# The tail of an attention and mixture-of-experts kernel: expert rows added partly in PSUM, GpSimd's sums timed, stores held behind the last load

## The chip, the cores and the metric

One core of a Trainium2 chip. The metric is the device time of one execution in microseconds (us); for the kernel before, the median of three runs is 376.15 us (375.78 to 376.67). Every time below is counted from the start of the profiled span.

## What is computed

A pre-norm transformer block on x of 8 batches x 512 tokens x 256 features, in float32: attention with a residual, then a mixture of 16 experts (two for each token) plus a shared expert, with a residual again.

```python
x = x + attn(layernorm(x))                       # per batch: softmax(q k^T) / 16 @ v
xf = layernorm(x)
shared = silu(xf @ Sg) * (xf @ Su) @ Sd          # Sg, Su 256x256, Sd 256x256
probs = softmax(xf @ Wr);  topk_p, topk_i = top_k(probs, 2)
routed = sum over the 2 chosen experts e of  topk_p * ( silu(xf @ Wg[e]) * (xf @ Wu[e]) @ Wd[e] )
out = x + routed + shared
```

For the tail of the kernel what matters is the last line: each output row is the residual, plus the shared expert's row, plus **two expert rows** that come from different experts and were written to DRAM (`y_by_token`) by indirect DMAs.

## The kernel before

**Stages.** Attention runs over the eight batches (up to about 200 us); then 20 "quads" of four 128-row expert tiles run, which scatter their results to `y_by_token` by DMAs of GpSimd; the shared expert (names beginning with `d_`) for batches 0 and 1 is done between the two, and for batches 2 to 7 in the tail, from about 320 us on. All products are made of three float32r products (high by high, high by low, low by high).

**Order.** Each engine has its own instruction stream, written by hand, and runs it strictly in order; engines meet through counting semaphores only (`wait_ge(S[...], n)`). There is no planner.

**The tail on TensorE.** For b = 3 to 7: `d_gu(b, 0)`, `d_gu(b, 1)` (gate and up products of one half f of the hidden features, into a pair of PSUM banks `hidden_banks(b, f)`, three pairs in turn in banks 0 to 5), then `d_dn(b - 1)` (the down product: 24 matmuls, into `down_banks` = banks 6 and 7, the same pair for every b from 1 to 6). Last comes `d_dn(7)`, into banks 2 to 5, a quarter of the rows in each. `d_dn(b)` waits for `dhl` (both halves of batch b's low part written) and, for b = 3 to 6, for `dsum >= b` (VectorE has emptied banks 6 and 7 of batch b - 1). `d_gu(b, f)` waits for the `dhl` of three halves earlier.

**Between the products, for each (b, f):** ScalarE applies Silu to the gate bank (`d_silu`, L812), VectorE multiplies it by the up bank and writes the product over the gate bank (`d_mul`, L1124, counted in `dhm`), ScalarE copies the high part to SBUF (`hi`, L674), and VectorE subtracts to get the low part (`lo`, L896, counted in `dhl`). ScalarE runs `d_silu(b, 0)`, `d_silu(b, 1)`, then `d_h(b)`.

**The additions.** The residual rows of a batch are loaded to SBUF in `res[b]`. `add_shared(b)` (L1137) adds banks 6 and 7 to `res[b]` in two VectorE instructions and counts `dsum`. The expert rows are loaded by SP's queue into `y[0][:, b]` and `y[1][:, b]`, 512 KB each (L507, `y_in{b}`). GpSimd adds `y[1]` to `y[0]` for all eight batches, each as soon as it has landed (L662, `y_summed`), and last adds the sum of batch 7 to `res[7]` (L666, `y_last`). VectorE adds the sums of batches 0 to 6 to `res[b]` (`add_experts`, L1278, `y_added`), at the places given by the dictionary `behind`: batches 0 and 1 behind the hidden work of batch 4, 2 and 3 behind 5, 4 behind 6, batch 5 between the two `d_mul` of batch 7, and batch 6 behind `d_h(7)`. At the very end VectorE adds the four quarters of `d_dn(7)` to `res[7]` (L1302), and each quarter is stored by its own DMA (L352), two from SP, two from ScalarE.

**SP's queue.** It issues y of batches 0 to 3, the input `x2T` of batch 6 (L384), y of 4 and 5, `x2T` of batch 7, y of 6 and 7, and then the stores of batches 0 to 6 in order (`store_final`, L514), each when its `y_added` and `dsum` counts are there.

Of the kernel before, what the change touches and what calls it, by code (L numbers as in the profile page):

```python
# [41 lines left out]
def block_kernel(nc, x_in, wq_in, wk_in, wv_in, wr_in, wg_in, wu_in, wd_in, sg_in, su_in, sd_in, out):  # L42
    B, N, D = x_in.shape
# [4 lines left out]
    FK = FS // P  # L48
    K = 2
# [4 lines left out]
    EARLY = 2  # L54
# [23 lines left out]
    with ExitStack() as ctx:  # L78
# [3 lines left out]
        def sem(name):  # L82
            return ctx.enter_context(nc.semaphore(name))
# [11 lines left out]
        def place(area, key, name, shape, dt=F32):  # L95
            size = 4
            for n in shape[1:]:
                size *= n
            at = places.get(key, 0)
            places[key] = at + size  # L100
            assert at + size <= (ATTN_BYTES if area is attn_area else LATE_BYTES), name
            start = attn_start if area is attn_area else late_start
            return nc.alloc_sbuf_tensor_at(name, shape, dt, offset=start + at)
# [81 lines left out]
        y = [place(attn_area, "D", "y0", [P, B, NT, D]), place(late_area, "D late", "y1", [P, B, NT, D])]  # L185
# [11 lines left out]
        res = [res_parts[k][:, j, :, :] for k, j in ((0, 0), (0, 1), (2, 0), (2, 1), (0, 2), (0, 3), (1, 0), (1, 1))]  # L197
# [67 lines left out]
        def q_banks(i):  # L265
# [14 lines left out]
            cx_in0 cx_in1 cx_in2 ct cxh cxl cgu cs chm cth chh chl cdn cyr c_out0 c_out1 cbest cdest cgate  # L280
            seen_step front_known xn2_half dx_in3 dx_in4 dx_in5 dx_in6 dx_in7 dgu dsi dhm dhh dhl ddn dsum
            res_in0 res_in1 res_in2 res_in3 res_in4 res_in5 res_in6 res_in7
            y_in0 y_in1 y_in2 y_in3 y_in4 y_in5 y_in6 y_in7 y_added y_summed y_last last_added out_done""".split()
        S = {n: sem(n) for n in names}

        block = ctx.enter_context(nc.Block())
# [28 lines left out]
        def down_banks(b):  # L315
            return bank[4:6] if b == 0 else bank[6:8]
# [42 lines left out]
        def _(sp):  # L359
# [148 lines left out]
                        .then_inc(S[f"y_in{b}"], 16)  # L508

            def store_final(b):  # L510
                sp.wait_ge(S["y_added"], b + 1)
                if b >= EARLY:
                    sp.wait_ge(S["dsum"], b + 1)
                sp.dma_start(out_v[ORDER[b]], res[b].rearrange("p j d -> p (j d)")).then_inc(S["out_done"], 16)  # L514

# [11 lines left out]
            load_x2T(7)  # L527
            load_y(B // 2 + 2)
            load_y(B // 2 + 3)
            for b in range(B - 1):  # L530
                store_final(b)
            for j in range(0, NT, 2):
                store_last_rows(sp, j)
# [4 lines left out]
        def _(pool):  # L538
            g = nc.gpsimd

            def hold(name, n):

                pool.wait_ge(S[name], n)
                pool.nop(nofuse=True)
# [111 lines left out]

            quads(pool, scatter_outputs)

            for b in range(B):
                pool.wait_ge(S[f"y_in{b}"], 32)  # L660
                rows = [y[k][:, b, :, :].rearrange("p j d -> p (j d)") for k in range(K)]
                g.tensor_tensor(rows[0], rows[0], rows[1], ALU.add).then_inc(S["y_summed"], 1)  # L662
            hold("y_summed", B)
            pool.wait_ge(S[f"res_in{B - 1}"], 16)
            last_rows = res[B - 1].rearrange("p j d -> p (j d)")
            g.tensor_tensor(last_rows, last_rows, rows[0], ALU.add).then_inc(S["y_last"], 1)  # L666


        @block.scalar
# [218 lines left out]
        def _(dve):  # L888
            v_ = nc.vector

            def hold(name, n):
                dve.wait_ge(S[name], n)
                dve.nop(nofuse=True)
# [178 lines left out]
            for j in second:  # L1072
                last = v_.tensor_scalar(xn[:, j, :], x[:, 0, j, :], rstd[0][:, j:j + 1], shift[0][:, j:j + 1],
                                        ALU.mult, ALU.add)
# [57 lines left out]
            def add_shared(b, to):  # L1132

                for m in range(2):
                    dve.wait_ge(S["ddn"], 2 * b + m + 1)
                    rows = to[:, 2 * m:2 * m + 2, :].rearrange("p j d -> p (j d)")
                    last = v_.tensor_tensor(rows, down_banks(b)[m][:, :], rows, ALU.add)  # L1137
                last.then_inc(S["dsum"], 1)
# [16 lines left out]
            for j in range(NT // 2, NT):  # L1155
                last = v_.tensor_scalar(xn2[1][:, j, 0:D], x[:, B - 1, j, :], rstd[1][:, j:j + 1], shift[1][:, j:j + 1],
                                        ALU.mult, ALU.add)
# [110 lines left out]
            add_early(1)  # L1268
            quads(dve, c_step)

            def add_experts(b):

                dve.wait_ge(S["y_summed"], b + 1)
                dve.wait_ge(S[f"res_in{b}"], 16)
                if b < B - 2:
                    dve.wait_ge(S["dsum"], b + 1)
                rows = res[b].rearrange("p j d -> p (j d)")
                v_.tensor_tensor(rows, rows, y[0][:, b, :, :].rearrange("p j d -> p (j d)"), ALU.add)\  # L1278
                    .then_inc(S["y_added"], 1)


            behind = {4: [0, 1], 5: [2, 3], 6: [4]}
            for b in range(EARLY, B):
                d_mul(b, 0)
                if b == B - 1:
                    add_experts(B - 3)
                d_mul(b, 1)
                d_h(b)
                if b == B - 1:
                    add_experts(B - 2)  # L1290
                    dve.wait_ge(S["y_added"], B - 1)
                if b > EARLY:
                    dve.wait_ge(S[f"res_in{b - 1}"], 16)
                    add_shared(b - 1, res[b - 1])
                for other in behind.get(b, ()):
                    add_experts(other)


            dve.wait_ge(S["y_last"], 1)
# [400 lines left out]
```

## Time and profile before

| | |
|---|---|
| time, median of three runs | 376.15 us (375.78 to 376.67) |
| the profiled execution | 378.38 us; its span 376.6 us |
| PE busy | 367.5 us, 98% |
| VectorE busy | 270.2 us, 72% |
| GpSimd busy | 224.2 us, 60% |
| ScalarE busy | 223.5 us, 59% |
| DMA | 86.93 MB, mean 231 GB/s |

The profile lists for each engine the time in which it worked (PE is TensorE, DVE is VectorE, ACT is ScalarE, POOL is GpSimd, SP only issues DMAs). The span is the time from the first to the last event of one execution; the execution's own time lies 1.8 us above it, and the median of the runs 0.45 us below it. The chain that ended last is the profile's own reconstruction, followed back from the last instruction, at each step to what released it. In a timeline an instruction's start, its length and, in brackets, the idle time of its engine before it are given. Starts of neighbours on VectorE overlap by about 0.08 us, so two instructions of 0.68 us last 1.28 us together.

### The profile page before, as it was taken

What the parts mean: (1) busy time and instruction counts of PE and PEld (TensorE: products, weight loads), DVE (VectorE), ACT (ScalarE), POOL (GpSimd) and SP (SyncE); (2) the same over time, 40 slices, a digit from 0 to 9 for tenths busy, and PEclk for the clock granted to TensorE, in tenths of its full rate; (3) what the DMA queues carried; (4) which work ended last, traced back from release to release, by engine and by line L of the source; (5) the groups of instructions that cost most, each with busy time, mean ns of one, the idle gap of its engine ahead of it and who ended that gap; (6) DMA issues with size and microseconds to landing.
All of it is one profiled execution on the core that took longest, in us unless ns stands there. A gap on an engine that the chain in (4) does not pass through costs nothing. (4 is left out here: it accounts for less than half of the span.)

```text
span 376.6 us, 8701 instructions
## 1 busy us (share of the span) xinstructions
PE 367.5 (98%) x2672; PEld 337.1 (90%) x2673; DVE 270.2 (72%) x774; ACT 223.5 (59%) x465; POOL 224.2 (60%) x255
## 2 busy tenths in 40 slices
PE   7999999999999999999999999999999999999994
PEld 7889898898989889898878999999999999888874
DVE  5877687978879788876686956555555554349996
ACT  3774957749384774927455566676677666422220
POOL 4102415766677676746867757766766777628580
PEclk9999999999999999999999999999999999999998
DMA  6998991532707144773677979665565595779974
GB/s 209 395 310 244 299 395 70 214 152 82 284 14 295 56 192 174 293 295 116 201 250 251 305 225 312 206 201 165 164 203 165 172 327 180 255 268 414 414 300 167
DMA packets 44561, 86.93 MB, mean 231 GB/s; under 512 B 6633, under 2 KB 31342, under 8 KB 42736
## 3 DMA queue, kind: packets, MB, share of 16 engines
q1 hardware_dynamic: 36560, 68.02, 52.8%
q0 software_dynamic: 6864, 16.93, 11.9%
q10 hardware_dynamic: 1104, 1.58, 1.2%
q8 instruction: 17, 0.28, 0.3%
q14 instruction: 16, 0.13, 0.1%
HBM read 48.19 MB, written 42.40 MB: 241 GB/s over the span
## 5 line engine op out<-in xcount | busy, mean ns | idle before, releaser
L653 POOL DMA_INDIRECT y_by_token<-cy,dest x79 | 77.8, 985 | 33.4 <-issue 18.8
L607 POOL DMA_INDIRECT rows_by_expert<-xn,slot x64 | 63.0, 984 | 21.8 <-issue 20.9
L690 ACT ACTIVATE xn<-x,shift,rstd 128x256 f32 (+1 forms) x58 | 30.2, 592 | 36.5 <-POOL shift L588 36.3
L1318 PE MATMUL bank<-we_hi,cxT_hi 128*128 (+1 forms) x158 | 46.2, 292 | 0.3 <-DVE cxT_lo L896 0.3
L1318 PE MATMUL bank<-we_hi,cxT_lo 128*128 (+1 forms) x158 | 44.5, 281 | 0.0
L1318 PE MATMUL bank<-we_lo,cxT_hi 128*128 (+1 forms) x158 | 44.4, 281 | 0.0
L580 POOL TENSOR_SCALAR var_eps<-mean_var 128x4 f32<-128x4 f32 x14 | 3.2, 227 | 51.7 <-DVE mean_var L916 51.5
L896 DVE TENSOR_TENSOR chT_lo<-bank,chT_hi 128x512 fp32r<-128x512 f32 (+1 forms) x20 | 13.7, 684 | 27.7 <-ACT chT_hi L674 27.7
L859 ACT ACTIVATE cy<-bank,gate 128x256 f32<-128x256 f32 x79 | 31.0, 475 | 3.6 <-PE bank L1318 1.0
L843 ACT ACTIVATE csilu<-bank 128x256 f32<-128x256 f32 (+1 forms) x40 | 15.2, 382 | 29.3 <-PE bank L1318 29.3
L1318 PE MATMUL bank<-v_hi,pT_hi 128*128 128x256 f32 x112 | 32.3, 288 | 0.0
L1318 PE MATMUL bank<-v_lo,pT_hi 128*128 128x256 f32 x112 | 31.6, 283 | 0.0
L1318 PE MATMUL bank<-v_hi,pT_lo 128*128 128x256 f32 x112 | 31.6, 283 | 0.0
L1318 PEld LDWEIGHTS bank<-we_hi,cxT_hi 128*128 128x128 f32 x158 | 29.7, 188 | 0.6 <-DVE cxT_lo L896 0.5
L1318 PEld LDWEIGHTS bank<-we_lo,cxT_hi 128*128 128x128 f32 x158 | 29.8, 189 | 0.0
L1318 PEld LDWEIGHTS bank<-we_hi,cxT_lo 128*128 128x128 f32 x158 | 29.7, 188 | 0.0
L922 DVE TENSOR_REDUCE neg_max<-bank 128x1 f32<-128x512 f32 x32 | 21.6, 689 | 10.6 <-PE bank L1318 10.5
L662 POOL TENSOR_TENSOR y<-y,y 128x1024 f32<-128x1024 f32 x8 | 20.0, 2500 | 14.9 <-DMA y<-y_by_token 14.8
L896 DVE TENSOR_TENSOR cxT_lo<-bank,cxT_hi 128x512 fp32r<-128x512 f32 x40 | 25.8, 686 | 4.0 <-ACT cxT_hi L674 3.9
L812 ACT ACTIVATE dh<-bank 128x512 f32<-128x512 f32 x14 | 8.4, 598 | 29.6 <-PE bank L1318 29.6
L1318 PE MATMUL bank<-xT_hi,q_hi 128*128 128x512 f32 x64 | 25.5, 398 | 0.0
L622 POOL TENSOR_TENSOR we_lo<-we_raw,we_hi_part 128x1536 f32 (+1 forms) x7 | 24.5, 3499 | 0.9 <-issue 0.9
(259 smaller groups left out, 1211.3 us busy)
## 6 DMA issues: line engine op xcount, KB each, us to landing
cx<-rows_by_expert SPq DMA_DIRECT2D x80, 130.0 KB
y<-y_by_token SPq DMA_DIRECT2D x16, 512.0 KB, 11.3
we_hi_dram<-we_hi_part SPq DMA_DIRECT2D x7, 768.0 KB, 5.4
x_dram<-x SPq DMA_DIRECT2D x8, 512.0 KB, 3.1
x<-in_L_attn_x SPq DMA_DIRECT2D x7, 512.0 KB, 7.8
x2T_dram<-x2T_a SPq DMA_DIRECT2D x3, 1024.0 KB
we_hi<-we_hi_dram SPq DMA_DIRECT2D x1, 3072.0 KB, 10.9
rows_by_expert<-pads SPq DMA_DIRECT2D x1, 2080.0 KB
```

The lines of the kernel that those rows point to most:

```text
L580: g.tensor_scalar(var_eps[k][:, :], mean_var[k][:, :, 1], EPS, None, ALU.add).then_inc(S[pm], 1)
L607: g.indirect_dma_start(rows_by_expert, bass.IndirectOffsetOnAxis(ap=slot[par][:, c:c + 1], axis=0), xn2[par][:, c % NT, :], None).then_inc ...
L622: g.tensor_tensor(we_lo[:, cols], we_raw[:, cols], part.bitcast(F32), ALU.subtract)\
L653: g.indirect_dma_start(y_by_token, bass.IndirectOffsetOnAxis(ap=dest[m][:, s:s + 1], axis=0), cy[m % 2][:, s, :], None, bounds_check=2 * T ...
L662: g.tensor_tensor(rows[0], rows[0], rows[1], ALU.add).then_inc(S["y_summed"], 1)
L690: last = a.activation(dst[:, j, 0:D], src, ACT.Identity, bias=shift[k][:, j:j + 1], scale=rstd[k][:, j:j + 1])
L812: a.activation(silu_of(b)[:, f, :], hidden_banks(b, f)[0][:, :], ACT.Silu).then_inc(S["dsi"], 1)
L843: a.activation(csilu[:, 2 * h:2 * h + n, :], bank[2 + h][:, :].rearrange("p (s c f) -> p s c f", s=2, c=2)[:, 0:n, 0, :], ACT.Silu).then_i ...
L859: a.activation(cy[m % 2][:, s, :], bank[6 + s // 2][:, s % 2 * D:(s % 2 + 1) * D], ACT.Copy, scale=gate[m][:, s:s + 1]).then_inc(S["cyr"], 1)
L896: return v_.tensor_tensor(dst, src, hi_half.bitcast(F32), ALU.subtract).then_inc(S[done], 1)
L922: v_.tensor_reduce(neg_max[:, n:n + 1], bank[n][:, :], AX, ALU.max, negate=True)\
L1318: last = t_.matmul(dst, l, r, start=(n == 0), stop=(n == 3 * len(terms) - 1))
```

## The change

The additions of the tail are given to the engines anew; TensorE's and ScalarE's streams stay as they are.

- GpSimd: sums the two expert rows of batches 0, 1, 3, 6 and 7 only (five in place of eight). It adds the sum of batch 0 to `res[0]` itself right after it is made. It waits for `dhm >= 12` (both `d_mul` of batch 5 done) before the sum of batch 3, and for `dhm >= 14` (both of batch 6) before that of batch 6. The sums of 7 and the addition to `res[7]` stay last.
- VectorE: batches 1, 3 and 6 get one addition of the sum each, as before. Batch 2 gets its two expert rows in two additions, `y_half` and `y_added`. Batches 4 and 5 get them in PSUM: `add_in_banks` adds `y[0]` and then `y[1]` to banks 6 and 7 in place (four instructions of 128x512), and then the banks to `res[b]` (two, as in `add_shared`).
- VectorE's order: see the end of the diff. The addition of batch 6 stands between the two `d_mul` of batch 7, and nothing but its `add_shared` is left behind `d_h(7)`.
- SP: all stores wait until both expert rows of batch 7 have landed; then they go in the order 0, 1, 2, 4, 3, 5, 6.

```diff
             def store_final(b):
-                sp.wait_ge(S["y_added"], b + 1)
-                if b >= EARLY:
+                if b == 0:
+                    sp.wait_ge(S["y_first"], 1)
+                elif b in (1, 2, 3, 6):
+                    sp.wait_ge(S["y_added"], [1, 2, 3, 6].index(b) + 1)
+                if b >= 4:
                     sp.wait_ge(S["dsum"], b + 1)
...
-            for b in range(B - 1):
+            sp.wait_ge(S[f"y_in{B - 1}"], 32)
+            for b in [0, 1, 2, 4, 3, 5, 6]:
                 store_final(b)
...
+            sum_rows(0)
+            pool.wait_ge(S["dsum"], 1)
+            add_sum(0, 1, "y_first")
+            sum_rows(1)
+            pool.wait_ge(S["dhm"], FK * 6)
+            sum_rows(3)
+            pool.wait_ge(S["dhm"], FK * 7)
+            sum_rows(6)
+            sum_rows(7)
+            add_sum(7, 5, "y_last")
...
+            def add_first(b):
+                dve.wait_ge(S[f"y_in{b}"], 32)
+                dve.wait_ge(S["dsum"], b + 1)
+                add_rows(b, 0, "y_half")
+
+            def add_second(b):
+                dve.wait_ge(S["y_half"], 1)
+                add_rows(b, 1, "y_added")
+
+            def add_in_banks(b, turn):
+
+                dve.wait_ge(S[f"y_in{b}"], 32)
+                for k in range(K):
+                    for m in range(2):
+                        if k == 0:
+                            dve.wait_ge(S["ddn"], 2 * b + m + 1)
+                        else:
+                            dve.wait_ge(S["y_banked"], 4 * turn + m + 1)
+                        v_.tensor_tensor(down_banks(b)[m][:, :],
+                                         y[k][:, b, 2 * m:2 * m + 2, :].rearrange("p j d -> p (j d)"),
+                                         down_banks(b)[m][:, :], ALU.add).then_inc(S["y_banked"], 1)
+                dve.wait_ge(S[f"res_in{b}"], 16)
+                for m in range(2):
+                    dve.wait_ge(S["y_banked"], 4 * turn + 3 + m)
+                    rows = res[b][:, 2 * m:2 * m + 2, :].rearrange("p j d -> p (j d)")
+                    last = v_.tensor_tensor(rows, down_banks(b)[m][:, :], rows, ALU.add)
+                last.then_inc(S["dsum"], 1)
...
+            def hidden(b, between=None):
                 d_mul(b, 0)
-                if b == B - 1:
-                    add_experts(B - 3)
+                if between:
+                    between()
                 d_mul(b, 1)
                 d_h(b)
-                if b == B - 1:
-                    add_experts(B - 2)
-                    dve.wait_ge(S["y_added"], B - 1)
-                if b > EARLY:
-                    dve.wait_ge(S[f"res_in{b - 1}"], 16)
-                    add_shared(b - 1, res[b - 1])
-                for other in behind.get(b, ()):
-                    add_experts(other)
+
+            hidden(2)
+            hidden(3)
+            shared_rows(2)
+            hidden(4)
+            shared_rows(3)
+            add_summed(1, 2)
+            add_first(2)
+            hidden(5, lambda: add_second(2))
+            add_in_banks(4, 0)
+            hidden(6, lambda: add_summed(3, 3))
+            add_in_banks(5, 1)
+            hidden(7, lambda: add_summed(6, 4))
+            dve.wait_ge(S["y_added"], 4)
+            shared_rows(6)
```

## Rows read from the trace of the kernel before

**Rows 1.** The page, part 1: busy time, share of the span, instructions.

```profile
PE 367.5 (98%) x2672; PEld 337.1 (90%) x2673; DVE 270.2 (72%) x774; ACT 223.5 (59%) x465; POOL 224.2 (60%) x255
```

**Rows 2.** Waits of PE over the span: total us, times, longest.

```profile
PE bank L1318 <- DVE dh_lo L896: 2.9, 1, 2.9
PE bank L1425 <- POOL minus_half L551: 1.3, 1, 1.3
```

**Rows 3.** The chain that ended last, its end: start us, us, what.

```profile
367.24 0.62 DVE bank L1124
...
369.25 4.54 PE bank L1318 x24
...
373.82 0.43 DVE res_late L1302
```

**Rows 4.** Timeline of PE: start us, us, then line, operation, tiles.

```profile
355.08 0.28 PE L1318 MATMUL bank<-sd_hi,dh_hi 128*128 128x256 f32 x1
...
363.50 0.28 PE L1318 MATMUL bank<-sd_hi,dh_hi_even 128*128 128x256 f32 x1
...
366.12 0.28 PE L1318 MATMUL bank<-sd_hi,dh_lo_even 128*128 128x256 f32 x1
369.25 0.38 PE L1318 MATMUL bank<-sd_hi,dh_hi 128*128 128x256 f32 x1 [2.86 <-DVE dh_lo L896]
...
370.59 0.42 PE L1318 MATMUL bank<-sd_lo,dh_hi 128*128 128x256 f32 x1
```

**Rows 5.** Windows: engines' busy us, then granted clock, DMA share, GB/s.

```profile
361.00:362.00 1.00, 1.00 (x6) 0.81 (x5) 1.00 (x1) 0.50 (x1) 1.00 (x1) 1.00 1.01 414
...
371.00:372.00 1.00, 1.00 (x7) 1.00 (x6) 1.00 (x4) 0.00 (x0) 0.00 (x0) 0.50 0.00 0
```

**Rows 6.** Timeline of GpSimd in the tail.

```profile
336.14 2.39 POOL L662 TENSOR_TENSOR y<-y,y 128x1024 f32<-128x1024 f32 x1 [8.27 <-DMA y<-y_by_token]
...
349.54 4.96 POOL L662 TENSOR_TENSOR y<-y,y 128x1024 f32<-128x1024 f32 x2 [1.86 <-DMA y<-y_by_token]
357.66 2.40 POOL L662 TENSOR_TENSOR y<-y,y 128x1024 f32<-128x1024 f32 x1 [3.16 <-DMA y<-y_by_token]
360.43 2.39 POOL L662 TENSOR_TENSOR y<-y,y 128x1024 f32<-128x1024 f32 x1 [0.37 <-DMA y<-y_by_token]
362.96 3.20 POOL L666 TENSOR_TENSOR res_late<-res_late,y 128x1024 f32<-128x1024 f32 x1
```

**Rows 7.** Timeline of VectorE in the tail.

```profile
342.28 6.48 DVE L1278 TENSOR_TENSOR res_early<-res_early,y 128x1024 f32<-128x1024 f32 x2
...
351.29 1.28 DVE L1137 TENSOR_TENSOR res_early<-bank,res_early 128x512 f32<-128x512 f32 x2
...
355.50 1.21 DVE L1278 TENSOR_TENSOR res_middle<-res_middle,y 128x1024 f32<-128x1024 f32 x1
...
360.45 3.45 DVE L1278 TENSOR_TENSOR res_early<-res_early,y 128x1024 f32<-128x1024 f32 x1
...
364.42 2.82 DVE L1278 TENSOR_TENSOR res_early<-res_early,y 128x1024 f32<-128x1024 f32 x1
```

**Rows 8.** Timeline of ScalarE: Silu of both halves of batch 7.

```profile
360.90 0.60 ACT L812 ACTIVATE dh<-bank 128x512 f32<-128x512 f32 x1 [2.35 <-PE bank L1318]
363.70 0.60 ACT L812 ACTIVATE dh<-bank 128x512 f32<-128x512 f32 x1 [2.20 <-PE bank L1318]
```

**Rows 9.** DMA issues at 342.8, 345.4, 356.7 and 363.9: median us to landing.

```profile
y<-y_by_token SPq DMA_DIRECT2D x2, 512.0 KB, 17.5
...
out<-res_early SPq DMA_DIRECT2D x1, 512.0 KB, 15.4
...
out<-res_middle SPq DMA_DIRECT2D x1, 512.0 KB, 8.7
...
out<-res_early SPq DMA_DIRECT2D x1, 512.0 KB, 2.7
```

**Rows 10.** Lines by form, 335 to 377 us: busy us, mean ns, idle before.

```profile
L1124 DVE TENSOR_TENSOR bank<-dh,bank 128x512 f32<-128x512 f32 x8 | 5.3, 686 | 4.5 <-ACT dh L812 4.5
```

More of the change, by code:

```diff
@@ L282, in block_kernel @@
             res_in0 res_in1 res_in2 res_in3 res_in4 res_in5 res_in6 res_in7
-            y_in0 y_in1 y_in2 y_in3 y_in4 y_in5 y_in6 y_in7 y_added y_summed y_last last_added out_done""".split()
+            y_in0 y_in1 y_in2 y_in3 y_in4 y_in5 y_in6 y_in7 y_first y_added y_half y_banked y_summed y_last last_added out_done""".split()
         S = {n: sem(n) for n in names}
@@ L657, in _, with sum_rows @@
             quads(pool, scatter_outputs)
-            for b in range(B):
+            def sum_rows(b):
                 pool.wait_ge(S[f"y_in{b}"], 32)
@@ L662, in _, with add_sum @@
                 g.tensor_tensor(rows[0], rows[0], rows[1], ALU.add).then_inc(S["y_summed"], 1)
[L663 to L666, printed above, removed]
+            def add_sum(b, summed, done):
+                hold("y_summed", summed)
+                pool.wait_ge(S[f"res_in{b}"], 16)
+                rows = res[b].rearrange("p j d -> p (j d)")
+                g.tensor_tensor(rows, rows, y[0][:, b, :, :].rearrange("p j d -> p (j d)"), ALU.add)\
+                    .then_inc(S[done], 1)
+            sum_rows(0)
[8 more added lines that the diff above has]
+            add_sum(7, 5, "y_last")
         @block.scalar
@@ L1269, in _, with add_rows, add_summed @@
             quads(dve, c_step)
-            def add_experts(b):
-                dve.wait_ge(S["y_summed"], b + 1)
+            def add_rows(b, k, done):
+                rows = res[b].rearrange("p j d -> p (j d)")
+                v_.tensor_tensor(rows, rows, y[k][:, b, :, :].rearrange("p j d -> p (j d)"), ALU.add)\
+                    .then_inc(S[done], 1)
+            def add_summed(b, summed):
+                dve.wait_ge(S["y_summed"], summed)
                 dve.wait_ge(S[f"res_in{b}"], 16)
@@ L1276, in add_experts @@
                     dve.wait_ge(S["dsum"], b + 1)
[L1277 to L1283, printed above, removed]
+                add_rows(b, 0, "y_added")
+            def add_first(b):
+                dve.wait_ge(S[f"y_in{b}"], 32)
+                dve.wait_ge(S["dsum"], b + 1)
+                add_rows(b, 0, "y_half")
@@ L1284, in _, with shared_rows @@
+            def shared_rows(b):
+                dve.wait_ge(S[f"res_in{b}"], 16)
+                add_shared(b, res[b])
+            def hidden(b, between=None):
                 d_mul(b, 0)
-                if b == B - 1:
-                    add_experts(B - 3)
+                if between:
+                    between()
                 d_mul(b, 1)
                 d_h(b)
-                if b == B - 1:
-                    add_experts(B - 2)
-                    dve.wait_ge(S["y_added"], B - 1)
```

## Prediction, made before the changed kernel was run

> **What bounds the kernel now.** Begin with the busy times: TensorE works 98% of the span [rows 1]. Read the waits next: they say where the missing 2% lies. One wait of 2.9 us stands out, for VectorE's `dh_lo`, and the next is 1.3 us, near the start [rows 2]. The chain that ended last puts the 2.9 us into the tail: VectorE's multiplication `d_mul(7, 1)` at 367.24, then ScalarE's copy and VectorE's `lo`, then `d_dn(7)`, 24 matmuls from 369.25 for 4.54 us, and one addition at 373.82 [rows 3]. TensorE's timeline shows the same gap: its last matmul before it starts at 366.12, the next at 369.25 [rows 4].
>
> Look at the pitch of the matmuls on both sides. The 23 steps from 363.50 to 366.12 are 0.114 us each [rows 4]. If `d_dn(7)` kept that pitch it would take some 3.0 us to its last result (0.12 more for its first matmul, 23 x 0.114, and 0.28 for the last one), not 4.54. The matmul at 370.59 is 0.42 long, those before the gap 0.28 [rows 4]. The windows say why: the granted clock is 1.00 (2.4 GHz) at 361 and 0.50 (1.2 GHz) at 371 [rows 5]. In this trace the clock fell after a gap of 2.9 us; the gap of 1.3 us [rows 2] is not followed by such a fall. So the late restart costs 2.8 us of waiting and 1.5 us of clock, together 4.3 us, and that is what a better tail can win.
>
> **Why `d_mul(7, 1)` is late.** The Silu that it needs ended at 363.70 + 0.60 = 364.30 [rows 8]; it ran at 367.24 [rows 3]. Between them VectorE finishes two additions of summed expert rows, 3.45 us from 360.45 and 2.82 us from 364.42, though the same instruction takes 1.21 us at 355.50 [rows 7]. Lay GpSimd's rows beside them: its sum ends at 360.43 + 2.39 = 362.82, VectorE's ends at 363.90, 1.08 later; GpSimd's last addition ends at 366.16, VectorE's at 367.24, 1.08 later [rows 6, 7]. And GpSimd's own addition, issued at 362.96 while VectorE worked, takes 3.20 instead of 2.4 us [rows 6]. So an addition of two SBUF operands on one engine stands still until the other has finished its own; which of the two started first decides. VectorE's instructions with a PSUM operand aren't held: two `add_shared` at 351.29 take 1.28 us together, beside a GpSimd sum that runs from 349.54 [rows 6, 7].
>
> The Trainium skill, page "SBUF — State Buffer", section "SBUF: two separate sides", states this as an exclusive lock of a shared port pair, held for a whole instruction by whoever starts first. The rows above agree. If the two shared the port as bandwidth instead, the addition of batch 6 would take about 3.2 us wherever it overlaps, TensorE would restart about 1 us later than in the sum below, and the time would be about 373.0; I weigh that no further.
>
> **The change, step by step.** TensorE's and ScalarE's orders don't change, and TensorE has no gap in the tail before 366.2 [rows 2, 4], so its times stand as long as nobody is late. I follow VectorE and GpSimd. Up to 342.28 VectorE's work is the same. Prices: addition of 128x1024 without contention 1.21, 1.1 to the next start [rows 7]; 128x512 with a PSUM operand 0.69 [rows 10], 0.60 from start to start [rows 7]; GpSimd's addition 2.4, and 0.14 between two (362.82 to 362.96) [rows 6].
>
> - GpSimd: sum 0 at 336.14 to 338.5, its new addition to `res[0]` to 341.1 (the two take 2.4 each), sum 1 to 343.6. Its second step is moved ahead of sum 1, so VectorE, free at 342.36, waits for it 1.3 us. Behind that wait stand the additions of 1 and 2 and all of batch 5. VectorE: batch 1 at 343.7, first rows of batch 2 at 344.9, `d_mul(5, 0)` at 346.05, second rows of batch 2 to 347.8, `d_mul(5, 1)`, `lo` twice, done at about 349.9. Before, two additions from 342.28 lasted until 348.76 [rows 7] because GpSimd was summing; now it stands in the wait for `dhm` and isn't. The wait costs nothing: the sum of 3, done at 351, is wanted at 354.
> - `add_in_banks(4)` from 349.9: batch 4's rows have landed by 349.54, when GpSimd's sum of 4 began before [rows 6]. Four additions in place and two to `res`, 6 x 0.60 + 0.1: done at 353.6. `d_dn(5)` needs the banks at 355.08 [rows 4]: 1.5 us to spare. Without that cover each further 0.1 us would be paid by TensorE.
> - Then `d_mul(6, 0)`, batch 3's addition (GpSimd is waiting, so 1.1), `d_mul(6, 1)` at 355.9 (Silu of that half ends at about 355.9), `lo` done at 357.9. `add_in_banks(5)` from 357.9; `d_dn(5)`'s last result comes at some 355.08 + 24 x 0.12 + 0.16 = 358.1; done at 361.5 against 363.50, when `d_dn(6)` wants the banks [rows 4]: 2 us to spare.
> - `d_mul(7, 0)` when its Silu is done, 360.90 + 0.60 = 361.50 [rows 8]. Batch 6's addition comes up at 362.15. GpSimd does the sums of 6 and 7 exactly where it did them, 357.66 and 360.43, for both began when a load landed [rows 6]. It holds the port until 362.82, VectorE gets it next, until 363.90, and GpSimd's last addition runs behind, until 366.16, as before. Now the Silu of (7, 1) ends at 364.30: VectorE is free before it. The stall of `d_mul(7, 1)` is gone: 364.32 in place of 367.24.
> - From `d_mul` to the first matmul it took 369.25 - 367.24 = 2.01 [rows 3]; two `lo` in a row make it 2.1: TensorE restarts at 366.4, 0.2 us after its last slot. I take the clock to stay at 1.00. Last result 366.4 + 3.0 = 369.4, before 373.8. `add_shared(6)` (1.3 us) and the first quarters fit in between, `y_last` is there since 366.16.
> - From the last addition's start to the end of the span it is 376.6 - 373.82 = 2.8 us [rows 3]. 369.4 + 2.8 = 372.2.
> - **Held stores.** Loads and stores share SP's queue. The last two loads take 17.5 us and land at 360.3; the store issued at 345.4 takes 15.4 and lands at 360.8, behind them [rows 9]. So the stores waited for the loads anyway, and holding them gives the loads little: I take 0, between 0 and 1.3 us (one store of 512 KB at the 414 GB/s of the window at 361 [rows 5]; a loss has no reason, as nothing is put ahead of the loads). But 4.2 MB of output now start at 360.4: the first lands 2.7 us later (as the store at 363.9 [rows 9]), seven more follow at 1.27 each: 372.0. The last quarter's own store, issued at 369.9, would land at about the same time, so the drain and the arithmetic end nearly together. The store at 356.7 landed only at 365.4 [rows 9], a sign of one slow DMA engine: I add 0.2 and take a span of **372.4 us**.
>
> The Trainium skill, page "DMA: Bandwidth & Descriptors", section "Queues, rings and completion order", says that a queue's descriptors are consumed in order by each DMA engine while completion isn't in order of issue. The 15.4 and 17.5 us fit the first half; by the second a store could end ahead of a load, and holding would gain more, which is the third rival below.
>
> The profiled execution's own time would be 372.4 + 1.8 = 374.2. The median of the runs stood 0.45 below the span, so the predicted time is **372.0 us**.
>
> **The unknown price.** No instruction of the trace reads and writes the same PSUM bank; `d_mul` reads one and writes another at 0.69 [rows 10]. The low end is 0.60 from start to start; the high end is reading and writing one after the other, 1.2. I take 0.60, for that is what both a PSUM read and a PSUM write cost. A gain over it is excluded by the element count, which is the same.
>
> **The rivals.**
> - GpSimd wins the port. If VectorE comes to batch 6's addition after 362.96 instead of 362.15 (bank additions of 0.8 us do it), GpSimd's last addition runs 362.96 to 365.4 and VectorE's until 366.5; `d_mul(7, 1)` follows, TensorE restarts at 368.5. Span 374.3 with a full clock, 375.0 if it falls again: 373.9 to 374.6. For it speaks a margin of only 0.8 us behind a chain of twelve VectorE instructions; against it, that most of that chain is reset by waiting for Silu. Chance 17%.
> - The drain is the bound. If the slow DMA engine needs 1.4 us for each 512 KB, eight take 2.7 + 7 x 1.4 from 360.4, landing at 372.9: span 373.3, 372.9 in the runs. Chance 10%.
> - The hold does speed the loads. If batch 7's rows land over 0.65 us earlier, GpSimd's last addition starts before VectorE arrives (362.15), and with 1.0 us gained it holds the port from about 361.9 to 364.2; VectorE's ends at 365.3, TensorE restarts at 367.4: 372.9. Against it: the row of 15.4. Chance 7%.
> - **Slower:** the additions in place cost as much as a read and a write in turn. At 1.2 us each, `add_in_banks(4)` ends at 356, 0.9 after TensorE wants banks 6 and 7, `add_in_banks(5)` at 365.7, 1.3 after `d_dn(6)` wants them, and TensorE comes to `d_dn(7)` at about 369.4. Three gaps near 1 us each; if the clock falls for all of `d_dn(7)`, its pitch is twice 0.114 (1.2 GHz, [rows 4, 5]), the last result comes at 375.0, the span is 377.8 and the run takes 377.3. At full clock it decides from 1.4 us an addition. Against it: 0.69 for a PSUM read and write together [rows 10]. Chance 6%.
>
> **The numbers.** The forecast (371.3 to 372.7) has 60%, the rivals 17, 10, 7 and 6. The likeliest gives 372.0. The range 371.2 to 374.7 takes in all but the slower rival and a few per cent at each edge; it would be narrower if the lock's margin were wider. About 0.2%, 0.75 us, is what a measurement of this kernel tells from no change: faster is below 375.4. The first four cases lie there but for an edge of the first rival: faster 0.89, same 0.05, slower 0.06.
>
> **What would show it.** Right: PE's wait for `dh_lo` shrinks from 2.9 to under 0.5 us, and no window behind 369 has a clock of 0.5; `add_in_banks` has four instructions near 0.69; the additions of batches 1, 2 and 3 are near 1.2 us and only that of batch 6 is longer (about 1.7); GpSimd's last addition still takes 3.2. Wrong: a new PE wait in front of `d_dn(5)` or `d_dn(6)` (the banks), an addition of batch 6 of over 3 us (the port), SP's last stores landing over 3 us behind the last addition (the drain). The sum would fall altogether if the clock dropped without the gap.

## The result and the profile after

The changed kernel takes **375.10 us** (median of 16 runs, 374.66 to 376.22) against 376.18 for the kernel before beside it (16 runs, 375.78 to 379.74): a ratio of 0.9955, interval 0.9938 to 0.9973. It is faster by 1.1 us (0.45%), and the prediction was 4.2 us (372.0, range 371.2 to 374.7). The direction was right; the time lies above the range. The profiled execution of the changed kernel has a span of 374.0 us and took 375.81; in every listed execution of either kernel the time is 1.8 us above the span.

First the view that the forecast was made for: the waits of TensorE over the whole span of the changed kernel (us in total, times, longest).

```profile
PE bank L1483 <- POOL minus_half L555: 1.3, 1, 1.3
PE bank L1455 <- ACT wk_hi L692: 0.9, 1, 0.9
```

The wait of 2.9 us for `dh_lo` [rows 2] isn't there any more. TensorE's timeline at the same place, the end of `d_dn(6)` and the beginning and end of `d_dn(7)`:

```profile
366.90 0.28 PE L1376 MATMUL bank<-sd_hi,dh_lo_even 128*128 128x256 f32 x1
367.22 0.39 PE L1376 MATMUL bank<-sd_hi,dh_hi 128*128 128x256 f32 x1
...
370.04 0.28 PE L1376 MATMUL bank<-sd_hi,dh_lo 128*128 128x256 f32 x1
```

The gap of 2.86 us [rows 4] has become 0.2, and `d_dn(7)` ends 3.1 us after it starts, at the pitch of the full clock. In this execution the whole tail stands 0.8 us later than in the profile before (`d_dn(6)` starts at 364.29, not at 363.50), for reasons ahead of the tail; all times below are read with that.

VectorE's timeline of the changed kernel (start, us, line, tiles):

```profile
344.06 1.23 DVE L1291 TENSOR_TENSOR res_early<-res_early,y 128x1024 f32<-128x1024 f32 x1 [0.93 <-POOL y L666]
345.21 1.22 DVE L1291 TENSOR_TENSOR res_middle<-res_middle,y 128x1024 f32<-128x1024 f32 x1
...
350.26 2.48 DVE L1320 TENSOR_TENSOR bank<-y,bank 128x512 f32<-128x512 f32 x4
352.65 1.28 DVE L1327 TENSOR_TENSOR res_early<-bank,res_early 128x512 f32<-128x512 f32 x2
...
358.67 2.48 DVE L1320 TENSOR_TENSOR bank<-y,bank 128x512 f32<-128x512 f32 x4
361.05 1.28 DVE L1327 TENSOR_TENSOR res_early<-bank,res_early 128x512 f32<-128x512 f32 x2
362.32 0.70 DVE L1142 TENSOR_TENSOR bank<-dh,bank 128x512 f32<-128x512 f32 x1
362.93 1.43 DVE L1291 TENSOR_TENSOR res_late<-res_late,y 128x1024 f32<-128x1024 f32 x1
365.11 0.70 DVE L1142 TENSOR_TENSOR bank<-dh,bank 128x512 f32<-128x512 f32 x1 [0.76 <-ACT dh L830]
...
370.35 0.42 DVE L1360 TENSOR_TENSOR res_late<-bank,res_late 128x256 f32<-128x256 f32 x1 [0.28 <-PE bank L1376]
```

The four additions in place take 2.48 us together, 0.60 from start to start. The additions of 1 and 2 take 1.2 us each, where two took 6.48 [rows 7]. Only that of batch 6, at 362.93, is held for a moment, and `d_mul(7, 1)` then waits 0.76 us for its Silu: VectorE is early, no longer late. Nearly all of that is as forecast, yet from the start of the last addition to the end of the span it is 374.0 - 370.35 = 3.65 us, where it was 2.8 [rows 3]. What stands in these 3.65 us? GpSimd's timeline, and then the end of the program by engine (first and last start, us; the length in ns), of the changed kernel:

```profile
358.46 4.81 POOL L666 TENSOR_TENSOR y<-y,y 128x1024 f32<-128x1024 f32 x2 [6.99 <-DMA y<-y_by_token]
363.42 3.19 POOL L672 TENSOR_TENSOR res_late<-res_late,y 128x1024 f32<-128x1024 f32 x1
```

```profile
L78 POOLq EVENT_SEMAPHORE  x2: 17/17/17, 373.9 to 373.9; - x2
L78 POOLq DRAIN  x1: 10424/10424/10424, 363.4 to 363.4; - x1
...
L78 SPq COMPARE_BRANCH  x1: 38/38/38, 373.0 to 373.0; - x1
```

SP has seen all stores land at 373.0. But GpSimd's queue ends with a DRAIN that starts with its last addition, at 363.42, and lasts 10.42 us: until 373.84. Only then do the engines meet, and the span ends at 374.0. The same view of the kernel before shows the same DRAIN, and nobody waiting for it:

```profile
L78 POOLq EVENT_SEMAPHORE  x2: 17/17/17, 376.4 to 376.5; - x2
L78 POOLq DRAIN  x1: 10429/10429/10429, 362.9 to 362.9; - x1
...
L78 SPq COMPARE_BRANCH  x1: 38/38/38, 376.2 to 376.2; - x1
```

It ended at 373.4, under the 2.8 us of the last store. This is one part of the miss. The other part is in the times: before's profiled execution took 378.38, 2.2 us above the median of its own runs, while the changed kernel's lies 0.7 above. Was the 2.9 us wait the rule, or an accident of that one execution?

### The profile page after: what moved, and what is told of

The parts are those of the page before. It is cut to its first block, busy times and chain, and to the rows that moved or that the text cites. A ratio compares the mean times of both kernels' runs of the same rounds, so it can differ in the third digit from the quotient of the medians.

```text
span 374.0 us, 8704 instructions
## 1 busy us (share of the span) xinstructions
PE 365.9 (98%) x2672; PEld 335.2 (90%) x2673; DVE 263.3 (70%) x780; ACT 223.0 (60%) x465; POOL 218.7 (58%) x253
## 4 chain that ended last, share of the span: by engine, by line
PE 86%; DMA 5%; DVE 3%; SPq 3%; issue 1%; ACT 1%; POOL 0%; DVEq 0%; ACTq 0%
PE bank L1376 68%; PE bank L1665 4%; PE bank L1383 4%; PE bank L1552 3%; PE bank L1691 2%; SPq L345 2%; DMA rows_by_expert<-xn,slot 2%; DMA rows_by_expert<-rows_by_expert 1%; PE bank L1508 1%; PE bank L1425 1%; PE bank L1423 1%; SPq L457 1%; DMA x<-in_L_attn_x 1%; DMA cx<-rows_by_expert 1%; PE bank L1433 1%
## 5 line engine op out<-in xcount | busy, mean ns | idle before, releaser
L914 DVE TENSOR_TENSOR chT_lo<-bank,chT_hi 128x512 fp32r<-128x512 f32 (+1 forms) x20 | 13.7, 684 | 29.1 <-ACT chT_hi L692 29.1
L1376 PE MATMUL bank<-xT_hi,q_lo 128*128 128x512 f32 x64 | 24.9, 390 | 0.0
```

What stands on the lines that cost most here:

```text
L914: return v_.tensor_tensor(dst, src, hi_half.bitcast(F32), ALU.subtract).then_inc(S[done], 1)
L1376: last = t_.matmul(dst, l, r, start=(n == 0), stop=(n == 3 * len(terms) - 1))
```

## The experiments

The theories: **A**, the clock's fall made the profiled execution dear, and the held stores' backlog lengthens the end; **E**, in the kernel before, VectorE and GpSimd reach the shared port nearly together and either may win; **F**, GpSimd's DRAIN sets the end; **H**, the hold brings batch 7's rows earlier. Each kernel ran in 5 rounds beside the kernel before. Runs 1 to 4, 5 to 8 and 9 to 12 are three groups, each on a chip of its own; the median of before was 376.50, 376.51 and 376.59 in them, and 376.18 beside the changed kernel. Kernels of different groups are compared by their ratios to before.

**1. The kernel before again.**

```diff
 (no edit)
```

> The kernel before, unchanged, so that each execution's span and granted clock are listed. Theory A (the profiled execution of before was a dear one: in it the clock fell during d_dn(7), in most it doesn't fall that early): most executions have a span of about 374.4 us and a mean clock of 0.998 or more, and a span of 376.6 goes with 0.995; the median stays near 376.2. Rival B (the clock falls in every execution and the profile was dear for another reason, as a load in the expert stage): the mean clock is 0.995 in all of them, whatever the span.

376.45 us. The spans of its 12 executions are 374.3 to 374.9 in ten, and 376.6 and 377.2 in two; of the 35 runs of before in this group six are above 377.5. So before has cheap executions and, once in five or six, dear ones some 2 us longer, and the profile shown ahead was of a dear one. (No cheap execution of the unedited kernel was profiled; what one looks like is read from runs 4 and 5.) The dear ones have mean clocks of 0.994 to 0.998, the cheap ones 0.996 to 1.000: that the profiled execution was a dear one holds, that the clock made it so doesn't follow. GpSimd and VectorE in the profiled (dear) execution of this run:

```profile
360.92 2.40 POOL L662 TENSOR_TENSOR y<-y,y 128x1024 f32<-128x1024 f32 x1 [0.47 <-DMA y<-y_by_token]
363.46 3.21 POOL L666 TENSOR_TENSOR res_late<-res_late,y 128x1024 f32<-128x1024 f32 x1
```

```profile
360.99 3.41 DVE L1278 TENSOR_TENSOR res_early<-res_early,y 128x1024 f32<-128x1024 f32 x1
```

VectorE came 0.07 us behind GpSimd's sum of 7 and stood for it; in the profile of before it was 0.02 us (360.45 against 360.43, [rows 6, 7]). That is the ground of theory E.

**2. TensorE kept at work in the gap.**

```diff
+            for n in range(20):
+                t_.matmul(bank[0][:, 0:D], sd_hi[:, 0, 0:P], sd_hi[:, 1, :], start=True, stop=True)
             d_dn(B - 1)
```

> The kernel before with 20 spare matmuls into bank 0 (nobody reads it) between d_dn(6) and d_dn(7): TensorE is kept at work through the gap of 2.9 us without anything else being moved. Theory A: the clock can't fall, d_dn(7) takes 3.1 us instead of 4.5 in the profile, but the median moves by 0.3 us or less, as the clock seldom falls. Rival B: 1.5 us faster in the median (374.7).

376.25 us, ratio 0.9985 (0.9969 to 1.0002): no difference. The clock is 0.999 or 1.000 in all 12, and two are still dear (377.87 and 378.19). So the clock doesn't make an execution dear. What its fall costs a dear one is 0 to 0.6 us here, not the 1.5 us of the forecast: the two of this run have a mean of 378.03, the two of the run above 378.67, the six of before in this group 378.02. So few executions don't settle it closer.

The profiled one is dear, and the spare matmuls fit into its gap:

```profile
366.29 2.56 PE L1678 MATMUL bank<-sd_hi 128*128 128x256 f32 x20
368.93 0.39 PE L1318 MATMUL bank<-sd_hi,dh_hi 128*128 128x256 f32 x1
```

In a cheap execution they don't fit: the gap there is 0.4 to 0.8 us (runs 4 and 5), so by an estimate `d_dn(7)` starts some 1.6 to 2 us later than without them. Yet the ten cheap spans of this run are 374.1 to 374.9, those of run 1 374.3 to 374.9. By this estimate a TensorE that comes some 2 us late costs a cheap execution nothing that these times show; its end is set elsewhere.

**3. The changed kernel without the hold.**

```diff
-            sp.wait_ge(S[f"y_in{B - 1}"], 32)
             for b in [0, 1, 2, 4, 3, 5, 6]:
```

> The changed kernel without SP's wait for batch 7's rows ahead of the stores (order 0, 1, 2, 4, 3, 5, 6 kept). Theory A (the held stores drain for 0.9 us behind the arithmetic): the end of the span comes 2.8 us after the start of the last addition in place of 3.65, the loads of batch 7 land at most 0.5 us later, and the median is 0.6 to 0.9 us below the changed kernel's 375.1. Rival C (the 0.85 us at the end are the last store's own scatter): no change beyond 0.2 us. Rival D (the hold was needed): batch 7's rows land later, the last GpSimd addition and batch 6's addition meet otherwise at the port, and it is slower by up to 2 us.

375.63 us, ratio 0.9974 (0.9959 to 0.9989), where the changed kernel had 0.9955 (0.9938 to 0.9973): some 0.7 us slower, though the intervals overlap, and theory A expected the opposite sign. GpSimd's timeline of it:

```profile
357.94 2.40 POOL L665 TENSOR_TENSOR y<-y,y 128x1024 f32<-128x1024 f32 x1 [6.79 <-DMA y<-y_by_token]
361.05 2.40 POOL L665 TENSOR_TENSOR y<-y,y 128x1024 f32<-128x1024 f32 x1 [0.71 <-DMA y<-y_by_token]
363.59 3.20 POOL L671 TENSOR_TENSOR res_late<-res_late,y 128x1024 f32<-128x1024 f32 x1
```

The sum of 7 waits 0.71 us for its rows; with the hold the sums of 6 and 7 run back to back. SP has all its stores at 372.5 here and the span ends at 374.2, with a DRAIN of 10.43 from 363.59 again. From the start of the last addition to SP's last store it is 2.5 us (372.5 - 370.03), with the hold 2.65 (373.0 - 370.35): the backlog of held stores is worth about 0.2 us, not 0.9, and the second half of theory A falls.

**4. The kernel before with the hold alone.**

```diff
+            sp.wait_ge(S[f"y_in{B - 1}"], 32)
             for b in range(B - 1):
                 store_final(b)
```

> The kernel before with nothing but SP's wait for batch 7's rows ahead of its stores. Theory A: batch 7's rows land no earlier than before (within 0.5 us), and since the end of before's arithmetic is 4 us later than the changed kernel's, the backlog is gone by then: no difference beyond 0.3 us. Rival D (the hold speeds the loads): the last sum of GpSimd starts 0.5 to 1.3 us earlier and the kernel is faster by as much.

377.89 us, ratio 1.0024 (1.0008 to 1.0041): slower, which neither theory expected. Ten of its 12 executions are dear (377.55 to 378.87), two cheap (376.04 and 376.20). Theory E explains it so: batch 7's rows land earlier, GpSimd's sum of 7 is due earlier, and VectorE loses the port in most executions in place of a few. That is argued, for no dear execution of this kernel was profiled. The profiled one is of the cheap kind, so it shows the other outcome; GpSimd, then VectorE:

```profile
357.71 5.95 POOL L663 TENSOR_TENSOR y<-y,y 128x1024 f32<-128x1024 f32 x2 [3.48 <-DMA y<-y_by_token]
363.81 3.19 POOL L667 TENSOR_TENSOR res_late<-res_late,y 128x1024 f32<-128x1024 f32 x1
```

```profile
360.18 1.22 DVE L1279 TENSOR_TENSOR res_early<-res_early,y 128x1024 f32<-128x1024 f32 x1
361.53 0.70 DVE L1125 TENSOR_TENSOR bank<-dh,bank 128x512 f32<-128x512 f32 x1
362.13 2.61 DVE L1279 TENSOR_TENSOR res_early<-res_early,y 128x1024 f32<-128x1024 f32 x1
```

VectorE's addition at 360.18 takes 1.22 us; GpSimd's next sum, due at 357.71 + 2.40 + 0.15 = 360.26, is the one that waits. TensorE's wait for `dh_lo` is 0.4 us in this execution, against 2.9 [rows 2]. The last GpSimd instruction starts at 363.81, and 363.81 + 10.42 + 0.15 is the span, 374.4. The end of this program:

```profile
L78 POOLq DRAIN  x1: 10419/10419/10419, 363.8 to 363.8; - x1
...
L78 SPq COMPARE_BRANCH  x1: 38/38/38, 373.8 to 373.8; - x1
```

So a cheap execution has TensorE's short wait, which was what the change was to win, without the change. Its end isn't early all the same: the DRAIN ends at 374.2, and SP sees the last store at 373.8, under half a microsecond before. Two ends stand there side by side.

**5. and 6. The order at the port, forced.** In the first GpSimd waits for VectorE's addition of batch 4 before its sum of 7, in the second VectorE waits for all of GpSimd's sums before that addition.

```diff
             for b in range(B):
+                if b == B - 1:
+                    pool.wait_ge(S["y_added"], 5)
                 pool.wait_ge(S[f"y_in{b}"], 32)
```

> The kernel before, with one wait more: GpSimd doesn't start its sum of batch 7 until VectorE's addition of batch 4 is done (y_added 5). Theory E (in before the two reach the shared port within some 0.1 us of each other, and either may win; the profiled execution was one that VectorE lost): now VectorE wins always, all executions have spans of about 374.4, the lowest of before's, with none at 376 and over; the fewer dear ones lower the median a little, to 376.2. Rival B (the dear executions have another cause): a fifth of them still lie at 378.

```diff
-                dve.wait_ge(S["y_summed"], b + 1)
+                dve.wait_ge(S["y_summed"], B if b == 4 else b + 1)
```

> The kernel before, with VectorE's addition of batch 4 waiting until GpSimd has made all eight sums: the order of the profiled execution, forced. Theory E: every execution is a dear one, spans of 376.1 to 377.2 and a median of 378.1 us, 1.6 above before. Rival B: no such shift of the median (below 377).

VectorE first: 376.71 us, ratio 1.0004 (0.9993 to 1.0014), and all 12 executions lie between 376.37 and 376.96, none dear; the median isn't lower, as GpSimd's last addition now always starts late (364.14 in its profile). GpSimd first: 379.26 us, ratio 1.0073 (1.0050 to 1.0096), all six between 378.78 and 380.52. Its waits of TensorE begin so:

```profile
PE bank L1318 <- DVE dh_lo L896: 3.4, 1, 3.4
```

Theory E holds from both sides: one order gives cheap executions alone, the other dear ones alone. The forced loss costs 2.55 us against the forced win. Against before it is 2.75 where theory E said 1.6; where the rest of 1.1 us lies is not shown. Two things stand beside it: in its profile batch 7's rows came 0.3 us late, with the sum of 7 waiting 0.60 for them, and its two longest executions, spans of 378.1 and 378.7, have a mean clock of 0.991, the four of 377.0 to 377.5 one of 0.995 to 0.997.

**7. and 8. GpSimd's last instruction moved, and then a late one put back.** The addition to `res[7]` is given to VectorE, behind `add_shared(6)`; the second kernel adds a memset of one column that nobody waits for.

```diff
             sum_rows(7)
-            add_sum(7, 5, "y_last")
...
             shared_rows(6)
+            dve.wait_ge(S["y_summed"], 5)
+            dve.wait_ge(S["res_in7"], 16)
+            add_rows(7, 0, "y_last")
```

> The changed kernel with one instruction moved: the addition of batch 7's sum to res[7] is made by VectorE behind its add_shared(6), not by GpSimd. Theory F (GpSimd's DRAIN at the end of the program, 10.4 us from the start of its last instruction, which is 7.2 behind that instruction's end, sets the end of the changed kernel, and of before where VectorE wins the port): GpSimd's last instruction now starts at about 360.9, its DRAIN ends at about 370.5, and the end is set by the last stores: 0.7 us or more faster than the changed kernel (median 374.4), although VectorE's last addition comes 0.2 us later. Rival A (the stores' backlog sets the end): no faster, or 0.2 us slower.

```diff
             sum_rows(7)
+            pool.wait_ge(S["dhl"], FK * B)
+            g.memset(token_no[:, 0:1], 0.0)
```

> The kernel of the run above with one GpSimd instruction added at the end of its stream: a memset of one column of a tile that nobody reads any more, held until VectorE has written the last low half (dhl 16, at about 367.1). Nothing waits for it. Theory F: its DRAIN ends 7.2 us or so behind it, at about 374.5, and the kernel is as slow as before or slower by up to 0.5 us against the changed kernel: median 375.6 to 376.3. Rival A: no change against the run above.

374.61 us (ratio 0.9951, 0.9934 to 0.9968) without it and 375.98 (0.9978, 0.9965 to 0.9991) with it. The end of the program of the first:

```profile
L78 POOLq EVENT_SEMAPHORE  x2: 17/17/17, 372.7 to 372.7; - x2
L78 POOLq DRAIN  x1: 9634/9634/9634, 360.1 to 360.1; - x1
...
L78 SPq COMPARE_BRANCH  x1: 38/38/38, 372.5 to 372.5; - x1
```

And of the second, with GpSimd's last instruction:

```profile
366.72 0.10 POOL L685 MEMSET token_no<- 128x1 f32 x1 [3.93 <-DVE dh_lo L915]
```

```profile
L78 POOLq EVENT_SEMAPHORE  x2: 17/17/17, 374.0 to 374.1; - x2
L78 POOLq DRAIN  x1: 7302/7302/7302, 366.7 to 366.7; - x1
...
L78 SPq COMPARE_BRANCH  x1: 37/37/37, 372.5 to 372.5; - x1
```

SP sees the last store at 372.5 in both. In the first the DRAIN ended at 369.7 and the span is 372.8; in the second a memset of 0.10 us that has no reader costs 1.4 us. The DRAIN is 10.42 with a last instruction of 3.2 us, 9.63 with one of 2.4, 7.30 with one of 0.10: it ends **7.2 us behind the end of GpSimd's last instruction**, each time. Theory F holds. How much the first wins on the changed kernel itself can only be read from ratios, 0.9951 against 0.9955 and 0.9962 (run 9): 0.2 to 0.4 us, inside the intervals, where 0.7 was expected; run 10 has the comparison within one group.

**9. The changed kernel again,** as the measure of the last three.

```diff
 (no edit)
```

> The changed kernel, unchanged, as the measure for the three others on this chip. Theory F: in every execution the end is GpSimd's last start plus 10.4 plus 0.15, spans of 373 to 374 and a median of 375.1.

375.28 us, ratio 0.9962 (0.9950 to 0.9974), spans 372.9 to 373.7, none dear. Its profile: last GpSimd start 362.68, span 373.3 = 362.68 + 10.43 + 0.15; SP's last store is seen at 372.2. GpSimd's timeline:

```profile
357.73 4.81 POOL L666 TENSOR_TENSOR y<-y,y 128x1024 f32<-128x1024 f32 x2 [7.09 <-DMA y<-y_by_token]
362.68 3.20 POOL L672 TENSOR_TENSOR res_late<-res_late,y 128x1024 f32<-128x1024 f32 x1
```

In the cheap execution of run 4 the same two sums began at 357.71 and took 5.95 us, for the second stood still beside VectorE's addition of batch 4. Here batch 4 was added in the banks, the second sum doesn't wait, and everything behind it on GpSimd is 1.1 us earlier.

**10. The addition to `res[7]` between the two `d_mul` of batch 7.**

```diff
             sum_rows(7)
-            add_sum(7, 5, "y_last")
...
+            def add_last_two():
+                add_summed(6, 4)
+                dve.wait_ge(S["y_summed"], 5)
+                dve.wait_ge(S["res_in7"], 16)
+                add_rows(7, 0, "y_last")
+
-            hidden(7, lambda: add_summed(6, 4))
+            hidden(7, add_last_two)
```

> The changed kernel with the addition of batch 7's sum to res[7] made by VectorE, between the two d_mul of batch 7 behind batch 6's addition. Theory F: GpSimd ends early, and VectorE's quarters follow TensorE again; d_mul(7, 1) is 0.1 to 0.3 us late, but the last addition starts 0.2 us earlier than where the addition stood behind add_shared(6): 374.4, 0.7 below the changed kernel. Rival G (GpSimd's sum of 7 isn't done when VectorE comes to it): VectorE waits up to 1 us between the two d_mul, TensorE's restart moves by as much, 375.2.

374.56 us (five runs, 374.20 to 375.18), ratio 0.9946 (0.9926 to 0.9965): 0.7 below the changed kernel beside it (eight runs, 374.66 to 375.48), as expected. TensorE waits 0.3 us for `dh_lo`. It isn't told apart from the other place of the addition (374.61).

**11. The same without the hold.**

```diff
-            sp.wait_ge(S[f"y_in{B - 1}"], 32)
             for b in [0, 1, 2, 4, 3, 5, 6]:
```

> The kernel of the run above without the hold of the stores. Theory H (the hold brings batch 7's rows 0.5 to 0.7 us earlier, because stores queued behind the loads take DMA time from them; this is what made the changed kernel without the hold slower): the sum of 7 comes 0.6 us later, VectorE waits for it between the two d_mul, and it is 0.4 to 0.7 us slower than the run above. Rival I (the hold does nothing for the loads and only delays stores): the same or 0.3 us faster.

375.00 us, ratio 0.9950 (0.9924 to 0.9975): 0.4 above the run before it, the lower edge of what theory H said; the two intervals overlap, so the time alone doesn't prove it. The sum of 7 waits again for its rows, and TensorE 0.7 us for `dh_lo`:

```profile
360.24 2.41 POOL L665 TENSOR_TENSOR y<-y,y 128x1024 f32<-128x1024 f32 x1 [0.41 <-DMA y<-y_by_token]
```

**12. The bank additions undone.**

```diff
             sum_rows(3)
+            sum_rows(4)
+            sum_rows(5)
...
-            add_in_banks(4, 0)
-            hidden(6, lambda: add_summed(3, 3))
-            add_in_banks(5, 1)
-            hidden(7, lambda: add_summed(6, 4))
...
+            shared_rows(4)
...
+            hidden(6, add_three_four)
+            shared_rows(5)
+            add_summed(5, 5)
+            hidden(7, lambda: add_summed(6, 6))
...
```

> The changed kernel with the additions in the banks undone: GpSimd sums the expert rows of batches 4 and 5 too (behind that of batch 3), and VectorE adds each sum in one instruction, batch 4's between the two d_mul of batch 6, batch 5's behind add_shared(5). Theory J (what the bank additions buy is that they don't take part in the contest for the port): VectorE's addition of batch 5 meets GpSimd's sum of 6, the sum of 7 and the last addition come 1 us later, and so does the DRAIN's end: 375.9 to 376.3. Rival K (the bank additions are only longer, 2.4 us for 1.1): the same as the changed kernel or up to 0.3 us faster.

378.54 us (five runs, 377.60 to 379.45), ratio 1.0056 (1.0037 to 1.0076): 3.3 us above the changed kernel of run 9, and over twice what theory J priced. VectorE's timeline shows why: it meets GpSimd at the port three times, not once.

```profile
353.91 2.96 DVE L1293 TENSOR_TENSOR res_middle<-res_middle,y 128x1024 f32<-128x1024 f32 x1
...
361.29 3.23 DVE L1293 TENSOR_TENSOR res_early<-res_early,y 128x1024 f32<-128x1024 f32 x1
...
365.04 2.81 DVE L1293 TENSOR_TENSOR res_late<-res_late,y 128x1024 f32<-128x1024 f32 x1
367.78 0.68 DVE L1144 TENSOR_TENSOR bank<-dh,bank 128x512 f32<-128x512 f32 x1
```

`d_mul(7, 1)` is back at 367.78, and TensorE waits 3.3 us. Here the late restart is no accident, and it shows in the median. But 3.3 us of wait and 3.3 us of time are not the same thing: the profiled execution is the shortest of the five, 375.8 against 373.3 in run 9, and after that gap TensorE ran on at the full clock (TensorE's timeline; then a window with the engines' busy us, granted clock, DMA share, GB/s):

```profile
369.87 0.39 PE L1384 MATMUL bank<-sd_hi,dh_hi 128*128 128x256 f32 x1 [3.29 <-DVE dh_lo L916]
...
371.00:372.00 1.00, 1.00 (x11) 1.00 (x10) 0.79 (x3) 0.00 (x0) 0.00 (x0) 1.00 0.12 49
```

This execution's mean clock is 0.999. The other four have 0.991 to 0.995 and spans of 376.7 to 377.7. If the clock is the difference, which these lists suggest and no second profile shows, its fall costs 0.9 to 1.9 us here, where VectorE's quarters wait for TensorE (idle 0.2 to 0.3 us before each of the last three).

## Why the prediction was wrong, point by point

- **"The late restart costs 2.8 us of waiting and 1.5 us of clock, together 4.3 us, and that is what a better tail can win."** This step failed. It took one execution for the kernel. The two ends of the contest are 0.02 us apart in rows 6 and 7, and the text named the lock, read its rule off three cases, and still took the outcome for fixed. Some five of six executions of before are cheap, and where a cheap one was profiled VectorE had won and the wait is 0.4 us (run 4) or 0.8 (run 5). The warning was on the table of times: the profiled execution took 378.38, the median was 376.15. I took the offset of the median from the span (0.45) for a constant of the measurement; the constant is 1.8, and the rest, 2.2 us, was the dear outcome. Set right, the sum goes from a span of 374.4 to 372.4, a time of 374.2 and a win of 2.0.
- **"From the last addition's start to the end of the span it is 376.6 - 373.82 = 2.8 us."** This failed too: the tail behind the last addition was taken as fixed, and GpSimd's DRAIN, hidden under the last store before, was in no term. In run 9 SP sees the last store at 372.2, and by the 0.3 us from there to the end of the span in run 7 it would have ended at 372.5; it ended at 373.3, 0.8 later. Against the forecast's 372.4 it is 0.9. Both corrections together give 376.2 - 2.0 + 0.9 = 375.1, the measured time, though a sum put right afterwards proves little by itself. The gain that was measured has another path than the one forecast. The cheap executions of before end with the same DRAIN (run 4), and GpSimd's last instruction starts at 362.7 (run 9) in place of 363.8 (run 4): 1.1 us, as much as the time fell. The stores had to come earlier as well, and did: SP sees the last one at 372.2 in place of 373.8, for VectorE's last addition starts at 369.5, right behind TensorE, and not some 0.8 us later behind its own additions of batch 6. That the sign of the forecast came out right is in part luck, as the wait that it set out to remove wasn't there in most executions.
- **The clock.** Its fall in the profiled execution is real [rows 5], but not tied to the gap: in run 12 a gap of 3.3 us wasn't followed by one before `d_dn(7)` was done. In the kernel before its price was too high: 0 to 0.6 in the time, for VectorE's last additions and the stores still had work (run 2), and in run 4 two dear executions have the same span, 376.1, at mean clocks of 0.994 and 0.999. Where VectorE follows TensorE at once it may cost 0.9 to 1.9 us, but that is argued from the lists of run 12, not shown.
- **The held stores.** "I take 0" for the loads was low. With the hold, SP sees batch 7's rows 28.8 to 29.0 us after the first load's issue in seven profiles (331.97 to 360.82 in the changed kernel's). Without it, GpSimd's sum of 7, which waits for the rows, starts 29.1 to 29.6 us after it in six (before, runs 1, 2, 3, 6 and 11). The means are 28.9 and 29.3: 0.4 us, read on two different engines. The stated bounds, 0 to 1.3, held it. The rival that built on it, GpSimd's last addition taking the port, didn't come: VectorE arrived at 362.93 (forecast 362.15, and 0.8 of shift), 0.3 us before the sum of 7 ended.
- **The drain of stores as the bound** didn't come: SP sees the last store at 373.0 in the profile, 372.2 without the shift of 0.8; forecast were 372.0 to 372.4.
- **Off by 0.3 to 0.4 us, without effect:** VectorE's wait for GpSimd's second sum, 0.93 and not 1.3, so `add_in_banks(4)` ran that much earlier than forecast; and the sum of 7, the addition of batch 6 and GpSimd's last addition, all earlier by the hold.
- **Right, each within 0.2 us when the shift of 0.8 is taken off:** GpSimd's sum of 6; `add_in_banks` of 4 and 5 in 3.7 us, done before TensorE wants the banks; the unknown price of an addition in place, 0.60 and not 1.2; batch 6's addition held until the sum of 7 is done; `d_mul(7, 1)` waiting for its Silu; TensorE's restart (forecast 366.4, measured 367.22 - 0.8); the full clock in `d_dn(7)`; the last addition at 369.4 (measured 370.35 - 0.8 = 369.55).
- **The port.** The Trainium skill, page "SBUF — State Buffer", section "SBUF: two separate sides", says that whichever of the two starts first has the shared pair for the whole instruction. The traces agree with both outcomes: where GpSimd was first, VectorE's addition of batch 4 took 3.41 us (run 1), and where VectorE was, it took 1.22 and GpSimd's two sums 5.95 in place of 4.81 (runs 4 and 9).

## What to carry to other kernels

Compare the profiled execution's time with the median of the runs before anything is costed: if it stands off by more than the spread of the others, the profile shows an outcome, not the kernel, and a contest whose two sides arrive within 0.1 us is the place to look. An instruction on an engine off the critical path can set the end through what the program does after it: end GpSimd's stream early, here at least 7.2 us before the last store lands. Additions with a PSUM operand can be worth their greater length when the other engine holds the port: undoing them cost 3.3 us here (run 12).

## What the runs showed of the hardware that was not expected

- GpSimd's DRAIN at the end of the program ends 7.2 us behind its last instruction, whether that is an addition of 2.4 or 3.2 us or a memset of 0.10 (runs 7, 8, 9). What it does in that time no run here shows.
- A port held for a whole instruction can make a kernel's time two-valued: forced to one order or the other, the same work takes 376.7 or 379.3 us (runs 5 and 6).
- Adding in place in a PSUM bank costs VectorE no more than reading one: 2.48 us for four additions of 128x512, 0.60 from start to start, as `add_shared`'s two of 1.28 together.
- A gap of 3.3 us on TensorE isn't always followed by a fall of its clock: 1.00 behind it, until `d_dn(7)` was done, in run 12; one of 2.9 us was followed by 0.50 in the kernel before [rows 5].
- Where stores are queued behind loads on the same queue the last load lands some 0.4 us later (28.9 us after the first issue without them, 29.3 with them).
